# Bf16 products that nobody reads in TensorE's longer gaps of a fused attention and product-key layer

## The chip, the cores and the metric

The kernel runs on one core of a Trainium2 chip. The metric is the device time of one execution in microseconds (us), as the median of several runs. Each core has five engines with instruction lists of their own that meet only in semaphores: TensorE (PE in the profile; its weight loads are PEld), VectorE (DVE), ScalarE (ACT), GpSimd (POOL) and SyncE (SP), which issues the DMAs here. TensorE writes to PSUM, eight banks of 128 partitions by 512 fp32 values. TensorE's clock is granted at one of two levels, 2.4 GHz (1.00 in the profile) or 1.2 GHz (0.50).

## The reference

```python
h = patches(x) @ tok_w.T + b                      # [32, 16, 128]
h = concatenate([h, txt], axis=1)                 # [32, 93, 128]
h = h + attn(layernorm(h))
h = h + ffn(layernorm(h))

def attn(h):            # linear attention, a running sum over the 32 steps of axis 0
    q, k = elu(h @ Wq.T) + 1, elu(h @ Wk.T) + 1;  v = h @ Wv.T      # 8 heads of 64
    for each step: state += v k^T;  out = state q
    return layer_norm(h + (0.125 * out) @ Wo.T, ln_gamma, ln_beta)

def ffn(h):             # product keys: 8 heads, 16 of 64 keys for each half query
    q = layer_norm(h @ Wq.T + bq)                 # over each head's 64
    s0, s1 = l2norm(q0) @ l2norm(keys0).T, l2norm(q1) @ l2norm(keys1).T
    top 16 of each; top 16 of their 256 sums; fi = ix0 + ix1; w = softmax(sums)
    return sum over heads and k of gelu(h . down[fi]) * w * up[fi]
```

Since `fi` is a sum of two indices under 64, only the first 128 rows of `down` and `up` are ever used.

## The kernel before

**Tiles.** The 93 positions by 32 steps are cut into 24 tiles of 128 tokens (4 positions by 32 steps): tiles 0 to 19 from the text, 20 to 23 from the image patches. A tile goes through every step below. The steps of a tile are functions with the tile's number as argument, and each engine has a hand-written list of calls, in which steps of some eight tiles are interleaved. Every step waits on semaphores of the steps it needs (`wait_ge`) and raises its own. On TensorE `empty(pe, prior)` waits besides until the step named last in the call has released the PSUM bank that is written: `hn2T_ps(22, "yn", 23)` waits for `hn2` of tile 22 and for `yn` of tile 23.

**A tile's way.** ScalarE normalizes (`hn`). TensorE transposes (`hnT_ps`, L332) and ScalarE copies (`hnT`). `qk_ps` (L338, 8 fp32 products of 128 columns into both `wide` banks), ScalarE's `neg`, `pos`, `exp` and GpSimd's `qk` (L2192) give queries and keys; `v_ps` (L345) the values. `at_ps` (L351, two bf16 products of 512 columns that lay the causal mask down, and L355), ScalarE's `at`, `ot_ps` (L364), `ot`, and `attn_ps` (L371, L373) are the attention. VectorE's `ln2s` (L1600) to `nm2_`, ScalarE's `yn`, GpSimd's `yg` and `h2`, VectorE's `ln3s` to `nm3_` and ScalarE's `hn2` make the second normalized input, which `hn2T_ps` (L379) transposes. `qc_ps` (L384, L386), `sq`, `var_ps` (L394), `sigma`, `vTa_ps` (L401) and `vTb_ps` (L407) make the centred queries; `norms_ps` (L423, L424, eight pairs of products of 2 and 4 columns) their norms; `scores_ps` (L415, 4 fp32 products of 256 columns) the key scores, which ScalarE copies (`scores`, L990).

VectorE then finds the best 16 of 64 in 16 lists (`topa`, `resta`, `topb`, `idxa`, `idxb`, L1651 to L1671), GpSimd builds 52 sums for each head (`cells`), VectorE the best 16 of these (`besta`, L1726, `brest`, `bestb`, `blast`), ScalarE the exponentials (`ctexp`, L1008). `kt1`, `kt2`, `kt3` (L444 to L459) with ScalarE's `ktA1`, `ktA2`, `ktA3` (L1035) transpose indices and weights. `one_hot` (L1764 to L1771, 39 VectorE instructions) makes bf16 one-hot matrices, and `hist1`, `hist2` (L466, 32 products of 48 columns each) the weights of the 128 expert rows, which ScalarE copies (`hs1`, `hs2`, L1040). `inner_ps` (L430, L432), `gelu`, GpSimd's `gs1`, `gs2`, `gate`, and `out_ps` (L485, L487), `outc` and a store end the tile. `one_hot(t)` overwrites what `hist1(t-1)` and `hist2(t-1)` read, and waits for both.

**Lists.** Tiles 13 to 22 are a loop on each engine (TensorE: `for i in range(13, 23)`, 20 calls); before and behind it the calls stand one by one. In the loop TensorE's turn `i` has `norms_ps(i-3)`, `at_ps(i-1)`, `hist1(i-7)`, `kt2(i-6)`, `ot_ps(i-1)`, `scores_ps(i-3)`, `attn_ps(i-1)`, `hn2T_ps(i-2)`, `hist2(i-7)`, `hnT_ps(i)`, `kt3(i-6)`, `qc_ps(i-2)`, `qk_ps(i)` and seven more, in this order.

**PSUM.** `wide` (2 banks): queries, keys, attention, scores. `mid`: values, `ot_ps`, `qc_ps`. `small`: transposes, `attn_ps`, norms, `out_ps`. `fourth`: `vTa_ps`, `inner_ps`. `fifth`: `kt1` to `kt3`, and small products at the start. `hist` (2 banks): the histograms, and the patch embedding at the start.

Of the kernel before, what the change touches and what calls it, by code (L numbers as in the profile page):

```python
# [67 lines left out]
def build(nc, xT, txt, identity, causal, centre, ind8, ind4, headmask, chunksel, tok_wT, tok_b, wqkT, wvT, woT, gamma,  # L68
          beta, ffn_wq, ffn_bq, ln_g, ln_b, keys, downT, up, groupsel, grouplow, out):
    with ExitStack() as ctx:  # L70
# [13 lines left out]
        ident_bf = sb("ident_bf", [P, P], BF16)  # L84
# [174 lines left out]
        def _(pe):  # L259
            mm = nc.tensor.matmul  # L260

            def wc(*prior):
                pe.wait_ge(S["ld_ffn"], 16 * len(FFN_LOADS))
                for c in range(CH):
                    last = mm(hist[:, 0, c * P:(c + 1) * P], fwq[:, c, :], cen[:], start=True, stop=True)
                last.then_inc(S["wc"], 1)
# [62 lines left out]
            def hnT_ps(t, *prior):  # L329
                pe.wait_ge(S["hn"], t + 1)  # L330
                empty(pe, prior)
                nc.tensor.transpose(small[:, 0, :], hns[:], ident[:]).then_inc(S["hnT_ps"], 1)  # L332
# [14 lines left out]
            def at_ps(t, *prior):  # L347
                pe.wait_ge(S["qk"], t + 1)
                empty(pe, prior)
                for b in range(2):  # L350
                    mm(wide[:, b, :], ident_bf[:], mask_bf[:].rearrange("p c i -> p (c i)"), start=True, stop=False,  # L351
                       skip_group_check=True)
                for h in range(NH):
                    r = DH * (h % 2)
                    last = mm(wide[:, h % 2, (h // 2) * P:(h // 2 + 1) * P], qks[r:r + DH, CH + h // 2, :],  # L355
                              qks[r:r + DH, h // 2, :], start=False, stop=True, skip_group_check=True)
                last.then_inc(S["at_ps"], 1)
# [10 lines left out]
            def attn_ps(t, *prior):  # L368
                pe.wait_ge(S["ot"], t + 1)
                empty(pe, prior)  # L370
                mm(small[:, 1, :], ident[:], hns[:], start=True, stop=False)  # L371
                for c in range(CH):
                    last = mm(small[:, 1, :], ots[:, c, :], wo[:, c, :], start=False, stop=(c == CH - 1))  # L373
                last.then_inc(S["attn_ps"], 1)
# [44 lines left out]
            def norms_ps(t, *prior):  # L419
                pe.wait_ge(S["vsq"], t + 1)  # L420
                empty(pe, prior)
                for c in range(CH):
                    mm(small[:, 3, 2 * c:2 * c + 2], sqs[:, c, :], i8[:, 0, 0:2], start=True, stop=True)  # L423
                    last = mm(small[:, 3, 8 + 4 * c:12 + 4 * c], vsqs[:, c, :], i4[:], start=True, stop=True)  # L424
                last.then_inc(S["norms_ps"], 1)
# [78 lines left out]
            ot_ps(0, "v", 0)  # L504
            pe.wait_ge(S["ld_wo"], 16)
            attn_ps(0, "hnT", 0)
            hnT_ps(1, "yn", 0)
            kT()
            b2()
# [33 lines left out]
            var_ps(1, "hn2T", 1)  # L543
            vTb_ps(1)
            at_ps(2, "pos", 2)
            norms_ps(1, "sigma", 1)
            ot_ps(2, "sq", 1)
            attn_ps(2, "ngm", 1)
            scores_ps(1, "at", 2)
            hnT_ps(3, "yn", 2)  # L550
            qk_ps(3, "scores", 1)
            conv2()
            conv3()
            v_ps(3, "ot", 2)
            hn2T_ps(2, "hnT", 3)
            at_ps(3, "pos", 3)
            ot_ps(3, "v", 3)
            pe.wait_ge(S["idbf"], 1)
            pe.wait_ge(S["set_pool"], 1)
# [11 lines left out]
            v_ps(4, "sq", 2)  # L571
            scores_ps(2, "pos", 4)
            hist2(0, "tokc", 0)
            at_ps(4, "scores", 2)
            hn2T_ps(3, "ngm", 2)
            pe.wait_ge(S["wgc"], 1)
# [17 lines left out]
            hnT_ps(5, "yn", 4)  # L594
            qk_ps(5, "scores", 3)
            v_ps(5, "ot", 4)
            out_ps(1, "hnT", 5)
            inner_ps(2, "gelu", 1)
            hn2T_ps(4, "outc", 1)
# [56 lines left out]
            vTa_ps(7, "vsq", 6)  # L656
            qk_ps(9, "scores", 6)
            norms_ps(6, "hnT", 9)
            v_ps(9, "sq", 7)
            var_ps(7, "ngm", 6)  # L660
            at_ps(9, "neg", 9)
# [2 lines left out]
            scores_ps(7, "at", 9)  # L664
            attn_ps(9, "sigma", 7)
            kt1(4, "ktA3", 3)
            kt2(4)
            hnT_ps(10, "yn", 9)
            qk_ps(10, "scores", 7)
# [32 lines left out]
            ot_ps(11, "v", 11)  # L702
            scores_ps(9, "at", 11)
            attn_ps(11, "ngm", 9)
            hn2T_ps(10, "yn", 11)
            hist2(5, "hs1", 5)
            hnT_ps(12, "hn2T", 10)
# [10 lines left out]
            for i in range(13, 23):  # L718
                norms_ps(i - 3, "outc", i - 9)
                at_ps(i - 1, "pos", i - 1)  # L720
                hist1(i - 7, "hs2", i - 8)
                kt2(i - 6)
                ot_ps(i - 1, "v", i - 1)
                scores_ps(i - 3, "at", i - 1)
                attn_ps(i - 1, "ngm", i - 3)
                hn2T_ps(i - 2, "yn", i - 1)
                hist2(i - 7, "hs1", i - 7)
                hnT_ps(i, "hn2T", i - 2)
                kt3(i - 6)
                qc_ps(i - 2, "ot", i - 1)  # L730
                qk_ps(i, "scores", i - 3)
                var_ps(i - 2, "hnT", i)
                vTa_ps(i - 2, "gelu", i - 8)
                out_ps(i - 8, "sigma", i - 2)
                vTb_ps(i - 2)
                v_ps(i, "sq", i - 2)
                kt1(i - 5, "ktA3", i - 6)
                inner_ps(i - 7, "vT", i - 2)
            norms_ps(20, "outc", 14)
            kt2(17)  # L740
            at_ps(22, "pos", 22)
            ot_ps(22, "v", 22)
            scores_ps(20, "at", 22)
            attn_ps(22, "ngm", 20)
# [5 lines left out]
            qk_ps(23, "scores", 20)  # L750
            out_ps(15, "hn2T", 21)
            qc_ps(21, "ot", 22)
            var_ps(21, "outc", 15)
            v_ps(23, "sq", 21)
            vTa_ps(21, "gelu", 15)
            kt1(18, "ktA3", 17)
            vTb_ps(21)
            at_ps(23, "neg", 23)
            norms_ps(21, "sigma", 21)
            kt2(18)  # L760
# [1 line left out]
            hist1(17, "hs2", 16)  # L762
            inner_ps(16, "vsq", 21)
            ot_ps(23, "v", 23)
            attn_ps(23, "ngm", 21)
            hist2(17, "hs1", 17)
            hn2T_ps(22, "yn", 23)
            qc_ps(22, "ot", 23)
            vTa_ps(22, "gelu", 16)
# [7 lines left out]
            norms_ps(22, "outc", 16)  # L777
            hist1(18, "hs2", 17)
            inner_ps(17, "vsq", 22)
            kt3(19)  # L780
            hn2T_ps(23, "ngm", 22)
            qc_ps(23, "sq", 22)
            vTa_ps(23, "gelu", 17)
# [2 lines left out]
            kt1(20, "ktA3", 19)  # L786
            vTb_ps(23)
            out_ps(17, "sigma", 23)
            norms_ps(23, "outc", 17)
            hist2(19, "hs2", 18)  # L790
            kt2(20)
            hist1(19, "hs2", 19)
            kt3(20)
            scores_ps(23, "scores", 22)
            inner_ps(18, "vT", 23)
            hist2(20, "hs1", 19)
            out_ps(18, "ngm", 23)
            hist1(20, "hs2", 20)
            inner_ps(19, "gelu", 18)
            out_ps(19, "outc", 18)  # L800
            inner_ps(20, "gelu", 19)
            kt1(21, "ktA3", 20)
            inner_ps(21, "gelu", 20)
            kt2(21)
            kt3(21)
            out_ps(20, "outc", 19)
            kt1(22, "ktA3", 21)
            kt2(22)
            kt3(22)
            hist1(21, "hs1", 20)  # L810
            hist2(21, "hs1", 21)
            inner_ps(22, "gelu", 21)
            kt1(23, "ktA3", 22)
            kt2(23)
            kt3(23)
            hist2(22, "hs2", 21)
            hist1(22, "hs2", 22)
            out_ps(21, "outc", 20)
            hist1(23, "hs1", 22)
            hist2(23, "hs1", 23)  # L820
            inner_ps(23, "gelu", 22)
# [685 lines left out]
        def _(dve):  # L1507
# [214 lines left out]
            def besta(t):  # L1722
                dve.wait_ge(S["cells"], t + 1)
                reuse(dve, S["ctexp"], t)
                for h in range(NH):
                    last = V.max(ctop[:, h, 0:8], cell[:, t % 2, 0, h, :])  # L1726
                last.then_inc(S["besta"], 1)
# [457 lines left out]
        def _(pool):  # L2185
# [7 lines left out]

            def yg(t):
                pool.wait_ge(S["yn"], t + 1)
                G.tensor_tensor(ygs[:], yns[:], gam[:], ALU.mult).then_inc(S["yg"], 1)  # L2196

            def h2(t):
# [4 lines left out]
            def shd(t):  # L2203
                pool.wait_ge(S["topb0"], t + 1)
                pool.wait_ge(S["topb1"], t + 1)
                G.tensor_tensor(under[:], top[:], top[:, :, 0:1].broadcast_to([P, LISTS, TOPK]),
                                ALU.subtract).then_inc(S["shd"], 1)

# [20 lines left out]
            def sz(t):  # L2229
                pool.wait_ge(S["sel"], t + 1)  # L2230
                pool.wait_ge(S["zr"], t + 1)
                G.tensor_tensor(szs[:], sels[:], zr[:].rearrange("p (h o) -> p h o", o=1).broadcast_to([P, NH, NCELL]),  # L2232
                                ALU.mult).then_inc(S["sz"], 1)

# [22 lines left out]

            def gs2(t):
                pool.wait_ge(S["gs1"], t + 1)
                f = hs[:, t % 2].rearrange("p s i t -> p s (i t)")  # L2260
                G.tensor_tensor(gs[:, 1], gs[:, 0], f[:, 2], ALU.add).then_inc(S["gs2"], 1)

# [255 lines left out]
```

## Time and profile before

| | |
|---|---|
| median of 3 runs | 744.22 us (744.1 to 746.3) |
| the profiled execution | 744.44 us, its span 742.7 us |
| mean granted TensorE clock | 0.878 |
| TensorE busy | 597.1 us, 80% of the span |
| VectorE busy | 654.0 us, 88% |
| ScalarE busy | 513.5 us, 69% |
| GpSimd busy | 338.7 us, 46% |
| chain that ended last | VectorE 46%, TensorE 36%, ScalarE 9%, issue 5%, GpSimd 3% |

The span runs from the first to the last instruction of the program; the execution's own time has 1.7 us more around it. Busy time is what the profiler records of each engine's instructions; TensorE's are pipelined, so a group of its products overlaps the next. A row of the timeline gives start, length, engine, line, operation, tiles, shape and count, and in brackets how long the engine was idle before it and what ended that. A fp32 product appears as two records.

### The profile page before, as it was taken

What the parts mean: (1) busy time and instruction counts of PE and PEld (TensorE: products, weight loads), DVE (VectorE), ACT (ScalarE), POOL (GpSimd) and SP (SyncE); (2) the same over time, 40 slices, a digit from 0 to 9 for tenths busy, and PEclk for the clock granted to TensorE, in tenths of its full rate; (3) what the DMA queues carried; (4) which work ended last, traced back from release to release, by engine and by line L of the source; (5) the groups of instructions that cost most, each with busy time, mean ns of one, the idle gap of its engine ahead of it and who ended that gap; (6) DMA issues with size and microseconds to landing.
All of it is one profiled execution on the core that took longest, in us unless ns stands there. A gap on an engine that the chain in (4) does not pass through costs nothing.

```text
span 742.7 us, 19197 instructions
## 1 busy us (share of the span) xinstructions
PE 597.1 (80%) x5319; PEld 492.2 (66%) x5342; DVE 654.0 (88%) x5536; ACT 513.5 (69%) x958; POOL 338.7 (46%) x470
## 2 busy tenths in 40 slices
PE   4798789778988888898898898898879787675664
PEld 3676678556767767687687777777667665564554
DVE  1547899999989999999999999999999989989952
ACT  4776775878777676878687787688688764555631
POOL 2113543545544335553653643654555434416434
PEclk9998999999898988989898898899999978766766
DMA  7300000000000000000000000000000000000000
GB/s 175 129 1 1 1 3 6 4 1 6 6 1 2 2 1 2 5 5 2 6 5 1 5 6 4 4 5 6 1 6 6 5 1 3 4 5 5 2 5 12
DMA packets 9925, 8.39 MB, mean 11 GB/s; under 512 B 2389, under 2 KB 8762, under 8 KB 9690
## 3 DMA queue, kind: packets, MB, share of 16 engines
q1 hardware_dynamic: 9818, 7.16, 3.6%
q8 instruction: 43, 0.70, 0.4%
q14 instruction: 64, 0.52, 0.2%
HBM read 5.63 MB, written 1.52 MB: 10 GB/s over the span
## 4 chain that ended last, share of the span: by engine, by line
DVE 46%; PE 36%; ACT 9%; issue 5%; POOL 3%; DMA 0%; SPq 0%; POOLq 0%; ACTq 0%; DVEq 0%
DVE ohlo L1768 7%; DVE idx L1671 6%; DVE idx L1666 5%; DVE rest L1656 5%; PE wide L338 4%; DVE top L1661 4%; DVE top L1651 4%; PE mid L386 4%; PE hist L466 4%; DVE clast L1746 3%; DVE wh L1771 3%; PE wide L415 3%; PE fourth L432 2%; DVE crest L1732 2%; DVE ctop L1739 2%
## 5 line engine op out<-in xcount | busy, mean ns | idle before, releaser
L2192 POOL TENSOR_TENSOR qks<-exs,poss 128x1024 f32<-128x1024 f32 x24 | 57.9, 2414 | 148.5 <-DVE wh L1771 84.1
L1768 DVE TENSOR_SCALAR ohlo<-kt 128x256 bf16<-128x256 bf16 x768 | 106.4, 234 | 0.0
L1666 DVE FIND_INDEX8 idx<-top,scs 128x8 uint32<-128x64 f32 x384 | 75.6, 217 | 0.0
L1671 DVE FIND_INDEX8 idx<-top,rest 128x8 uint32<-128x64 f32 x384 | 75.3, 218 | 0.0
L1656 DVE MATCH_REPLACE8 rest<-top,scs 128x64 f32<-128x64 f32 x384 | 75.2, 208 | 0.0
L466 PE MATMUL hist<-wh,ohlo 128*128 128x48 bf16 x1536 | 55.6, 195 | 20.9 <-ACT hs L1040 12.3
L2223 POOL TENSOR_TENSOR cell<-sv 128x64 f32<-128x64 f32 (+1 forms) x144 | 58.8, 443 | 29.7 <-issue 26.7
L466 PEld LDWEIGHTS hist<-wh,ohlo 128*128 128x128 bf16 x1536 | 52.1, 104 | 26.3 <-issue 13.1
L338 PE MATMUL wide<-hnTs,wqk 128*128 128x128 f32 x384 | 62.1, 330 | 3.6 <-ACT hnTs L913 3.6
L338 PEld LDWEIGHTS wide<-hnTs,wqk 128*128 128x128 f32 x384 | 59.3, 243 | 5.2 <-ACT hnTs L913 4.2
L1040 ACT ACTIVATE hs<-hist 128x384 f32<-128x384 f32 x96 | 41.3, 483 | 28.2 <-PE hist L466 28.2
L1651 DVE MAX8 top<-scs 128x8 f32<-128x64 f32 x384 | 52.6, 210 | 5.0 <-ACT scs L990 4.7
L415 PE MATMUL wide<-kbd,vTs 128*128 128x256 f32 x192 | 51.8, 417 | 2.5 <-ACT vTs L974 2.5
L1661 DVE MAX8 top<-rest 128x8 f32<-128x64 f32 x384 | 51.5, 209 | 0.0
L2196 POOL TENSOR_TENSOR ygs<-yns,gam 128x128 f32<-128x128 f32 x24 | 11.0, 460 | 77.6 <-ACT yns L948 77.6
L1771 DVE TENSOR_TENSOR wh<-kt,ohhi 128x1024 bf16<-128x1024 bf16 x72 | 45.3, 684 | 0.0
L415 PEld LDWEIGHTS wide<-kbd,vTs 128*128 128x128 f32 x192 | 37.8, 207 | 10.8 <-ACT vTs L974 3.2
L2232 POOL TENSOR_TENSOR szs<-sels,zr 128x416 f32<-128x416 f32 x24 | 21.2, 883 | 45.7 <-DVE zr L1756 29.9
L2256 POOL TENSOR_TENSOR gs<-hs 128x512 f32<-128x512 f32 x24 | 30.5, 1271 | 21.5 <-issue 11.8
L386 PE MATMUL mid<-hn2T_r,wcT 128*128 128x128 f32 x192 | 39.8, 371 | 0.0
L386 PEld LDWEIGHTS mid<-hn2T_r,wcT 128*128 128x128 f32 x192 | 34.0, 266 | 8.2 <-issue 8.2
L379 PE MATMUL small<-ident,hn2s 128*128 128x128 f32 x24 | 7.9, 329 | 38.7 <-ACT yns L948 32.1
(184 smaller groups left out, 1825.3 us busy)
## 6 DMA issues: line engine op xcount, KB each, us to landing
hs<-in_xT_dram SPq DMA_DIRECT2D x1, 1536.0 KB
out_dram<-out_sb SPq DMA_DIRECT2D x93, 16.0 KB, 1.5
h_all<-in_txt_dram SPq DMA_DIRECT2D x4, 240.0 KB, 4.9
wqk<-in_wqkT_dram SPq DMA_DIRECT2D x1, 512.0 KB, 3.7
wtok<-in_tok_wT_dram SPq DMA_DIRECT2D x1, 384.0 KB
h_all<-in_txt_dram SPq DMA_DIRECT2D x4, 64.0 KB, 2.1
wv<-in_wvT_dram SPq DMA_DIRECT2D x1, 256.0 KB, 4.4
fwq<-in_ffn_wq_dram SPq DMA_DIRECT2D x1, 256.0 KB
```

Source lines behind the costliest of these rows:

```text
L338: last = mm(wide[:, c // CH, (c % CH) * P:(c % CH + 1) * P], wqk[:, c * P:(c + 1) * P], hnTs[:], start=True, stop=True)
L386: last = mm(mid[:, c * P:(c + 1) * P], wcT[:, c, :], hn2T_r[:, t % RING, :], start=False, stop=True, skip_group_check=True)
L415: last = mm(wide[:, c // 2, (c % 2) * 256:(c % 2 + 1) * 256], vTs[:, c, :], kbd[:].rearrange("p a b -> p (a b)"), start=True, stop=True)
L466: last = mm(hist[:, g // 8, (g % 8) * 48:(g % 8) * 48 + 48], ohlo[:, c * NGRP + group].rearrange("p l q -> p (l q)"), wh[:].rearrange("p s ...
L1651: last = V.max(top[:, n, 0:8], scs[:, n, :])
L1656: last = V.match_replace(rest[:, n, :], top[:, n, 0:8], scs[:, n, :], LOW)
L1661: last = V.max(top[:, n, 8:16], rest[:, n, :])
L1666: last = V.max_index(idx[:, n, 0:8], top[:, n, 0:8], scs[:, n, :])
L1671: last = V.max_index(idx[:, n, 8:16], top[:, n, 8:16], rest[:, n, :])
L1768: V.tensor_scalar(ohlo[:, :, i, :], lo, i - MIDDLE, None, ALU.is_equal)
L1771: last = V.tensor_tensor(wh[:, s], k[:, 2 + s:3 + s].broadcast_to([P, HI, 2 * P]), ohhi[:], ALU.mult)
L2223: last = G.tensor_tensor(c[:, :, first:first + rows * cols].rearrange("p m (a b) -> p m a b", a=rows), lists[:, :, 0, a:a + rows].rearrang ...
```

## The change

The change adds a helper to TensorE's list and calls it at 38 places (28 written one by one, and one in the loop of ten turns):

```diff
+            def warm(n, bank, *prior):
+
+                empty(pe, prior)
+                for _ in range(n):
+                    mm(bank, ident_bf[:], mask_bf[:].rearrange("p c i -> p (c i)"), start=True, stop=True)
```

Each call waits until `prior` has released the bank, then issues `n` products of the bf16 identity (128x128) and the bf16 mask (128x512), each over the whole bank, which nothing reads: the next step in that bank starts a new sum. The operands are those of the first products of `at_ps`. The calls, each between the two steps named:

```diff
             attn_ps(0, "hnT", 0)
+            warm(7, wide[:, 0, :], "at", 0)
             hnT_ps(1, "yn", 0)
...
             at_ps(2, "pos", 2)
+            warm(4, fifth[:], "bclT", 0)
             norms_ps(1, "sigma", 1)
...
             hnT_ps(3, "yn", 2)
+            warm(4, fifth[:], "bclT", 0)
             qk_ps(3, "scores", 1)
...
             hn2T_ps(2, "hnT", 3)
+            warm(6, fifth[:], "bclT", 0)
             at_ps(3, "pos", 3)
+            warm(4, fifth[:], "bclT", 0)
             ot_ps(3, "v", 3)
...
+            warm(4, fifth[:], "ktA3", 0)
             at_ps(4, "scores", 2)
...
+            warm(5, fifth[:], "ktA3", 1)
             out_ps(1, "hnT", 5)
...
+            warm(8, fifth[:], "ktA3", 3)
             v_ps(9, "sq", 7)
...
+            warm(3, hist[:, 0, :], "hs1", 3)
             kt2(4)
...
             attn_ps(11, "ngm", 9)
+            warm(10, fourth[:], "gelu", 4)
             hn2T_ps(10, "yn", 11)
...
                 attn_ps(i - 1, "ngm", i - 3)
+                warm(10, fourth[:], "gelu", i - 8)
                 hn2T_ps(i - 2, "yn", i - 1)
...
             at_ps(22, "pos", 22)
+            warm(7, hist[:, 0, :], "hs2", 15)
             ot_ps(22, "v", 22)
...
+            warm(5, fourth[:], "gelu", 15)
             var_ps(21, "outc", 15)
...
             vTb_ps(21)
+            warm(8, small[:].rearrange("p a b -> p (a b)"), "sigma", 21)
             at_ps(23, "neg", 23)
...
             ot_ps(23, "v", 23)
+            warm(4, wide[:, 0, :], "scores", 21)
             attn_ps(23, "ngm", 21)
             hist2(17, "hs1", 17)
+            warm(18, wide[:, 0, :], "scores", 21)
             hn2T_ps(22, "yn", 23)
...
             inner_ps(17, "vsq", 22)
+            warm(4, mid[:], "sq", 22)
             kt3(19)
+            warm(20, mid[:], "sq", 22)
             hn2T_ps(23, "ngm", 22)
...
             out_ps(17, "sigma", 23)
+            warm(10, wide[:, 0, :], "scores", 22)
             norms_ps(23, "outc", 17)
...
             kt3(20)
+            warm(5, mid[:], "sq", 23)
             scores_ps(23, "scores", 22)
             inner_ps(18, "vT", 23)
+            warm(18, mid[:], "sq", 23)
             hist2(20, "hs1", 19)
...
             inner_ps(19, "gelu", 18)
+            warm(16, mid[:], "sq", 23)
             out_ps(19, "outc", 18)
...
             inner_ps(21, "gelu", 20)
+            warm(4, mid[:], "sq", 23)
             kt2(21)
...
             out_ps(21, "outc", 20)
+            warm(17, mid[:], "sq", 23)
             hist1(23, "hs1", 22)
```

Left out are five calls of 3, 4 or 5 products into `mid` around `kt2` and `kt3` of tiles 21 to 23.

On VectorE and GpSimd five steps get one more wait each, for a step of the tile before that reads what they overwrite, on a semaphore of their own engine:

```diff
 besta(t):   dve.wait_ge(S["cells"], t + 1); reuse(dve, S["ctexp"], t)
+            reuse(dve, S["brest"], t)
 yg(t):      pool.wait_ge(S["yn"], t + 1)
+            reuse(pool, S["h2"], t)
 shd(t):     ...
+            reuse(pool, S["shm"], t)
 sz(t):      ...
+            reuse(pool, S["wn"], t)
 gs2(t):     pool.wait_ge(S["gs1"], t + 1)
+            reuse(pool, S["gate"], t)
```

## Rows read from the trace of the kernel before

**Rows 1.** The page: granted TensorE clock in 40 slices, tenths.
```profile
PEclk9998999999898988989898898899999978766766
```

**Rows 2.** Windows, three stages: busy us (instructions), clock, DMA share, GB/s.
```profile
core 0: us, PE busy (x) PEld busy (x) DVE busy (x) ACT busy (x) POOL busy (x), PEclk, DMA share, GB/s
0.00:80.00 80.00, 59.01 (x408) 48.20 (x411) 38.54 (x294) 51.60 (x88) 17.13 (x31) 0.94 0.26 71
80.00:600.00 520.00, 443.87 (x4070) 365.22 (x4089) 504.98 (x4340) 396.70 (x739) 261.07 (x357) 0.91 0.02 4
600.00:742.70 142.70, 94.24 (x846) 78.82 (x844) 110.46 (x904) 65.16 (x133) 60.48 (x82) 0.72 0.02 5
```

**Rows 3.** The same view, stretches around falls of the clock.
```profile
25.70:29.10 3.40, 1.44 (x12) 1.00 (x10) 1.73 (x7) 2.09 (x6) 0.63 (x2) 1.00 0.00 0
254.00:257.80 3.80, 3.12 (x50) 2.88 (x46) 3.80 (x39) 3.07 (x7) 3.07 (x5) 1.00 0.01 2
257.80:261.20 3.40, 3.40 (x15) 2.63 (x14) 3.40 (x34) 0.58 (x2) 1.87 (x4) 0.50 0.01 2
614.90:619.00 4.10, 0.00 (x0) 0.00 (x0) 4.10 (x37) 1.93 (x6) 2.27 (x3) 1.00 0.01 2
643.50:650.30 6.80, 6.43 (x55) 5.48 (x54) 5.63 (x56) 3.69 (x7) 2.86 (x4) 0.50 0.01 2
```

**Rows 4.** VectorE's waits from 600 us on: total, times, longest.
```profile
DVE ohhi L1764 <- PE hist L466: 7.9, 2, 4.2
DVE top L1651 <- ACT scs L990: 3.5, 2, 2.0
DVE ohhi L1764 <- ACT kt L1035: 3.0, 1, 3.0
DVE ctop L1726 <- ACT cte L1008: 1.4, 1, 1.4
DVE ohhi L1764 <- issue: 1.2, 1, 1.2
```

**Rows 5.** The timeline, TensorE: start, length, and idle time before.
```profile
20.34 0.59 PE L351 MATMUL wide<-mask_bf,ident_bf 128*128 128x512 bf16 x2 [1.45 <-POOL qks L2192]
...
40.01 0.38 PE L351 MATMUL wide<-mask_bf,ident_bf 128*128 128x512 bf16 x1 [0.55 <-POOL qks L2192]
...
448.11 0.30 PE L379 MATMUL small<-ident,hn2s 128*128 128x128 f32 x1 [2.47 <-ACT yns L948]
...
603.89 3.62 PE L415 MATMUL wide<-kbd,vTs 128*128 128x256 f32 x8
...
630.78 1.99 PE L415 MATMUL wide<-kbd,vTs 128*128 128x256 f32 x8 [0.85 <-ACT vTs L974]
...
632.83 0.28 PE L423 MATMUL small<-i,sqs 128*128 128x2 f32 x2
...
643.15 0.45 PE L379 MATMUL small<-ident,hn2s 128*128 128x128 f32 x1 [4.72 <-DVE norm L1640]
...
657.20 0.56 PE L423 MATMUL small<-i,sqs 128*128 128x2 f32 x2 [2.54 <-ACT out_sb L1063]
...
660.18 0.57 PE L424 MATMUL small<-i,vsqs 128*128 128x4 f32 x2
...
717.27 0.96 PE L466 MATMUL hist<-wh,ohlo 128*128 128x48 bf16 x32 [1.50 <-ACT hs L1040]
...
727.91 1.46 PE L466 MATMUL hist<-wh,ohlo 128*128 128x48 bf16 x32 [4.13 <-DVE wh L1771]
```

**Rows 6.** The timeline, ScalarE and VectorE, waits for TensorE.
```profile
32.78 1.02 ACT L917 ACTIVATE negs<-wide 128x1024 f32<-128x1024 f32 x1 [1.04 <-PE wide L338]
...
71.33 0.30 DVE L1600 BATCH_NORM_STATS2 stats<-small 128x6 f32<-128x128 f32 x1 [1.72 <-PE small L373]
...
75.26 1.11 DVE L1651 MAX8 top<-scs 128x8 f32<-128x64 f32 x8 [0.81 <-ACT scs L990]
...
208.62 0.30 DVE L1600 BATCH_NORM_STATS2 stats<-small 128x6 f32<-128x128 f32 x1 [1.58 <-PE small L373]
```

More of the change, by code:

```diff
@@ L803, in _ @@
             inner_ps(21, "gelu", 20)
+            warm(4, mid[:], "sq", 23)
             kt2(21)
             kt3(21)
+            warm(4, mid[:], "sq", 23)
             out_ps(20, "outc", 19)
             kt1(22, "ktA3", 21)
+            warm(3, mid[:], "sq", 23)
             kt2(22)
             kt3(22)
+            warm(5, mid[:], "sq", 23)
             hist1(21, "hs1", 20)
@@ L813, in _ @@
             kt1(23, "ktA3", 22)
+            warm(3, mid[:], "sq", 23)
             kt2(23)
             kt3(23)
+            warm(5, mid[:], "sq", 23)
             hist2(22, "hs2", 21)
```

## The prediction

> **What bounds the kernel now.** I read the page's digits of the granted TensorE clock first, since the change aims at TensorE's gaps: nines and eights up to the last sixth, then sevens and sixes [rows 1]. The table of three stages says who is busy where. From 80 to 600 us VectorE works 505.0 of 520 us (97%) while TensorE works 85% at a mean clock of 0.91: VectorE is the bound there, and a faster TensorE gives nothing but the waits that VectorE still has. In the first 80 us VectorE works 48%, in the last 142.7 us 77% and the clock is 0.72 [rows 2]. So what the change can win lies at the two ends.
>
> Next I looked at what TensorE did before its clock fell. From 25.7 to 29.1 us it was busy 1.44 of 3.4 us at full clock, from 614.9 to 619 not at all, and behind both stands half clock. But from 254 to 257.8 it was busy 3.12 of 3.8 us, much of it with the two- and four-column products of `norms_ps`, and from 257.8 the clock was at half too [rows 3]. So half clock follows gaps, and it also follows stretches that the page counts as busy.
>
> Last, VectorE's own waits in the last 142.7 us: 7.9 us for `hist` products, 3.5 for the copied scores, 3.0 for `ktA3`, 1.4 for `ctexp`, 1.2 ahead of an `ohhi` with no releaser named. That is 17.0 us of VectorE's idle time; behind them is a tail of some 13 us in which VectorE has finished (the final `hist1` starts at 727.91) [rows 4, 5].
>
> **What a fill costs.** A product of 128x512 bf16 takes 0.38 us alone, and two take 0.59 us together, so each further one costs 0.21 us at full clock; its weight load runs beside the product ahead of it [rows 5]. At half clock I take twice that, 0.42 us, because an equal group, `scores_ps`, goes from 1.99 to 3.62 us [rows 5]. There are 28 calls outside the loop with 211 products and 10 in it with 100: 311 products, 65 us of TensorE's time at full clock and 131 at half. Each call waits for a release that the engine behind it has passed earlier (of `gelu`, `scores`, `sq`, `bclT`, `ktA3`), so I cost that wait at nothing; its cover is that these ScalarE steps stand well ahead in ScalarE's list.
>
> The fills stand ahead of waiting instructions, so the question is whether they are longer than the gap. In the loop `hn2T_ps` waits 2.47 us for `yn` in the row shown (eleven rows like it, 2.47 to 2.63); ten products are 2.1 us: they fit. Ahead of `hn2T_ps(23)` the gap is 4.72 us and twenty products are 4.2; ahead of the last `hist1` it is 4.13 and seventeen are 3.6; ahead of `norms_ps(23)` 2.54 and 2.1 [rows 5]. All fit at full clock and none at half. What is queued behind a fill that overruns is the whole of TensorE's list, and behind that the chain `hn2T`, `qc_ps`, `sq`, `var_ps` in the loop and the last histograms at the end.
>
> **What the clock gives back.** Term by term; "full" below supposes that the fill ahead keeps the clock.
>
> A, first tile: `qk_ps(1)` at 29 us runs wholly at half clock; ScalarE waits 1.04 us for it before `neg(1)` at 32.78 [rows 3, 6]. ScalarE is busy up to that wait, so the gain ends there: 1.0 us.
>
> B, 66 to 75 us: VectorE waits 1.72 us for `attn_ps(2)` and 0.81 us for the scores of tile 1 [rows 6], both behind `ot_ps(2)`, `attn_ps(2)` and `scores_ps(1)` at half clock. The scores group alone gives 1.6 us back (3.62 to 1.99), the others more, so both waits close: 2.5 us.
>
> C, 80 to 600 us: VectorE is idle 15 us of 520, but most of that is not TensorE's. The largest wait for TensorE is 1.58 us at 208.62 [rows 2, 6]. Between nothing and some 4 us I take 1.5.
>
> D, the scores waits of the tail (3.5 us) and the 1.2 us ahead of `one_hot(19)`: one of the first lies behind `norms_ps(21)` and `scores_ps(21)`, the latter 1.6 us too long; `norms_ps` in eight groups takes 3.4 us at half clock (657.20 to the end of the one at 660.18) with 0.56 us for its first pair, against 0.28 for a pair at full clock [rows 5], so 1.7 more. All of the 4.7 us goes.
>
> E, `ktA3(20)`, 3.0 us: behind it is TensorE's chain from 643.15 (`hn2T_ps(23)`, `qc_ps`, `vTa_ps`, `hist2`, `var_ps`) and `norms_ps(23)`, nearly all at half clock. From 643.5 to 650.3 TensorE is busy 6.4 us at half clock [rows 3], and `norms_ps` takes its 3.4; half of both is 4.9, more than 3.0: all goes.
>
> F, `ctexp`, 1.4 us, behind `out_ps(19)` and `inner_ps(20)` at half clock: all goes.
>
> G, the 7.9 us for histograms: each half takes 1.46 us at half clock and 0.96 at full [rows 5]. Between two `one_hot` calls lie two halves and two ScalarE copies of them, and the copies stay. Three or four halves by 0.5 us: 2.0.
>
> H, the end behind 727.9: two halves, an inner product and an output product, with GpSimd's three long operations between: 1.5.
>
> The tail is D 4.7 + E 3.0 + F 1.4 + G 2.0 + H 1.5 = 12.6 us, if the clock held everywhere. It won't: the row from 254 to 257.8 has half clock behind a busy stretch of such products, the tail has `norms_ps` and the histograms closer together than any other stage, and no fill stands inside them. I take four fifths, 10.0. The bounds are 4 us (only waits with a long fill directly ahead) and 12.6.
>
> **The added waits** on VectorE and GpSimd name a semaphore that the same engine's earlier instruction has raised long before (`brest(t-1)` before `besta(t)`, `h2(t-1)` before `yg(t)`). No row shows one; the nearest is the 1.2 us of idle time with no releaser named, the only such time among all the waits that VectorE's list already has in the tail [rows 4]. So they cost 1.2 us at most and nothing at least. I take nothing: on both engines the awaited step ends at least one other step earlier.
>
> **Sum.** 1.0 + 2.5 + 1.5 + 10.0 = 15.0 us. The profiled execution took 744.44 us, 1.74 beyond its span of 742.7 and 0.2 over the median of 744.22, so 744.4 - 15.0 = 729.4.
>
> A rule gives another figure. The Trainium skill (TensorE: Matmul & The Clock Gate, section "HAM oscillation — how this bites in real kernels") reckons the penalty as the throttled time by one minus 1.2/2.4. The three stages hold about 183 us at half clock, so by the rule it would be 91 us, and the time 653. The trace does not bear that out: VectorE alone works 654.0 us (the three stages together), and in the middle it waits for TensorE hardly at all.
>
> **Rivals.**
> Full gain: the clock holds nearly everywhere, and C gives 3 to 4 us as well. 1.0 + 2.5 + 3.5 + 12.6 + a little = 20 to 21 us, 724. For it: the longest idle stretches are just those filled. Against: the rows from 254 to 261.2 [rows 3]. Chance 0.14.
>
> Small gain: `norms_ps` and the histograms decide. The clock falls behind them whatever stands before, each fall lasts into the next chain, and the tail keeps only 2 to 4 us of its 12.6, the first 80 us about 2. That is 4 to 8 us, near 738. For it: half clock from 257.8 behind a busy TensorE [rows 3]. Chance 0.24. The Trainium skill (same page, Part 1) says that in modelling the ramp penalty is below 1% of a typical span, which here would be at most 7.4 us, so 737 or more; the tail's waits of 17.0 us [rows 4] speak for more than that.
>
> No change (within 0.3%, 2.2 us, about what a measurement of this kernel tells apart): the waits that close at one place open at the next, as ScalarE's chain of table loads and copies comes late instead. For it: ScalarE's copies stand in every histogram wait. Against: D and E have ScalarE idle, waiting for TensorE. 743.5. Chance 0.05.
>
> Slower: the long fills run at half clock. Ten products then take 4.2 us in 2.5, seventeen 7.1 in 4.1, twenty 8.4 in 4.7: 1.7, 3.0 and 3.7 us too long. With the other three long fills of the tail (18, 18 and 16 products) at 3 us each that is about 17 us of TensorE's time, and some 14 of it on the chain. Against gains of 3.5 in front that is 755; it ends slower from the point where two such overruns reach VectorE and nothing of D to H comes in. Against it: where TensorE idled before a fall [rows 3], it now works, and the fall should not come. Chance 0.05.
>
> **Range and chances.** The forecast's own range is 726 to 735 (tail 6.5 to 12.6, C from nothing to 3), chance 0.52. Taking in the full gain and most of the small one, 722.5 to 739 holds a little over 8 in 10. Faster by over 0.3% are the forecast, the full gain and nearly all of the small gain: 0.89. Same 0.06, slower 0.05.
>
> **What would show it.** In the profile after: the clock digits of the last ten slices at 9 instead of 6 and 7; VectorE's waits for `scs`, `ktA3` and `ctexp` in the tail gone and the two for `hist` shortened by half a microsecond a half; TensorE's waits on L379 near nothing, with the fills ending ahead of `yn`; `qk_ps(1)` at 2 us; VectorE's busy time unchanged near 654. The prediction is wrong if the tail's clock stays below 0.85, if fill products appear at 0.42 us spacing in front of `hn2T_ps` or `hist1`, or if VectorE's idle time ahead of `besta` grows.

## The result and the profile after

The changed kernel takes 739.47 us as the median of 17 runs (737.91 to 743.67); the kernel before, in 17 runs, 744.22 (739.65 to 749.76). The ratio is 0.9933, with a 95% interval of 0.9912 to 0.9955: faster by 4.9 us, a third of the 15.0 that were predicted, and just above the upper end of the range (739.0). The profiled execution took 738.51 us with a span of 736.7, 6.0 less than the span before. The ratios here and below come from the runs in the fast state alone, so they are not always the quotient of the two medians beside them.

The page of the changed kernel, against [rows 1]:

```profile
PE 646.4 (88%) x5653; PEld 500.3 (68%) x5653; DVE 654.6 (89%) x5536; ACT 512.9 (70%) x958; POOL 338.4 (46%) x470
...
PEclk9998999999999879989889889889889898699987
```

TensorE is recorded busy 49 us more. The last eight slices stand mostly at 8 and 9 instead of 6 and 7, but in slices 5 to 32 there are as many eights as before (eleven). The same three stages as in [rows 2]:

```profile
0.00:80.00 80.00, 61.87 (x433) 48.61 (x433) 40.23 (x306) 52.64 (x89) 17.09 (x31) 0.96 0.25 71
80.00:600.00 520.00, 474.52 (x4226) 372.09 (x4225) 502.50 (x4317) 393.69 (x737) 259.89 (x357) 0.92 0.02 4
600.00:736.70 136.70, 110.03 (x998) 79.62 (x996) 111.84 (x917) 66.53 (x135) 61.45 (x83) 0.88 0.02 5
```

The clock rose from 0.72 to 0.88 in the last stage, and in the middle, where over a hundred fill products were added, from 0.91 to 0.92. VectorE's waits in the tail, which answer to [rows 4]:

```profile
DVE ohhi L1800 <- PE hist L472: 6.1, 2, 3.4
DVE top L1686 <- ACT scs L1025: 3.2, 1, 3.2
```

The 3.0, 1.4 and 1.2 us are gone, the histograms' 7.9 are 6.1, and the two waits for scores that made 3.5 us have given way to a single one of 3.2 us for another tile.

Since VectorE's list is the same in both kernels, the start of the same instruction in both traces gives the lead of the changed kernel at any point. `ln2s(1)` starts at 46.13 us before and 44.97 after: a lead of 1.2 us. At the top values of tile 7 it is 4.1 us (211.41 and 207.28). At `ln2s(22)`, the end of the loop, it has turned into a lag of 1.5 us (580.19 and 581.73). At `one_hot(23)` it is a lead of 6.1 us (720.86 and 714.75). So between tile 7 and the end of the loop 5.7 us went, and the tail gave 7.7. Not all of the 5.7 can be the loop's: from `ln2s(10)` to `ln2s(11)`, ahead of the loop's first fill, the lead already falls from 4.2 to 2.1 us.

### The profile page after: what moved, and what is told of

It reads as the page before. It is cut to its first block, busy times and chain, and to the rows that moved or that the text cites. A ratio compares the mean times of both kernels' runs of the same rounds, so it can differ in the third digit from the quotient of the medians.

```text
span 736.7 us, 19887 instructions
## 1 busy us (share of the span) xinstructions
PE 646.4 (88%) x5653; PEld 500.3 (68%) x5653; DVE 654.6 (89%) x5536; ACT 512.9 (70%) x958; POOL 338.4 (46%) x470
## 4 chain that ended last, share of the span: by engine, by line
DVE 43%; PE 22%; issue 12%; ACT 12%; POOL 6%; POOLq 0%; ACTq 0%; DVEq 0%
DVE idx L1701 7%; DVE rest L1691 7%; DVE top L1686 5%; DVE ohlo L1804 5%; PE wide L421 4%; POOL qks L2228 4%; DVE idx L1706 4%; PE wide L361 3%; DVE top L1696 3%; PE hist L472 3%; PE mid L370 3%; DVE ctop L1762 3%; DVE crest L1768 2%; DVE wh L1807 2%; ACT L962 2%
## 5 line engine op out<-in xcount | busy, mean ns | idle before, releaser
L472 PE MATMUL hist<-wh,ohlo 128*128 128x48 bf16 x1536 | 52.1, 191 | 11.2 <-ACT hs L1075 6.9
L472 PEld LDWEIGHTS hist<-wh,ohlo 128*128 128x128 bf16 x1536 | 48.5, 101 | 17.5 <-issue 10.3
L344 PE MATMUL wide<-hnTs,wqk 128*128 128x128 f32 x384 | 51.9, 293 | 2.8 <-ACT hnTs L948 2.7
L344 PEld LDWEIGHTS wide<-hnTs,wqk 128*128 128x128 f32 x384 | 48.8, 206 | 4.5 <-ACT hnTs L948 3.5
L421 PE MATMUL wide<-kbd,vTs 128*128 128x256 f32 x192 | 49.8, 405 | 1.5 <-ACT vTs L1009 1.5
L361 PEld LDWEIGHTS wide<-qks 64*128 64x128 f32 x384 | 32.3, 250 | 14.7 <-issue 14.7
L970 ACT ACTIVATE atm<-wide 128x1024 f32<-128x1024 f32 x24 | 24.5, 1022 | 24.6 <-PE wide L361 24.6
L1025 ACT ACTIVATE scs<-wide 128x1024 f32<-128x1024 f32 x24 | 24.5, 1022 | 21.1 <-PE wide L421 14.8
```

Of the source, the lines that this page charges most:

```text
L344: last = mm(wide[:, c // CH, (c % CH) * P:(c % CH + 1) * P], wqk[:, c * P:(c + 1) * P], hnTs[:], start=True, stop=True)
L421: last = mm(wide[:, c // 2, (c % 2) * 256:(c % 2 + 1) * 256], vTs[:, c, :], kbd[:].rearrange("p a b -> p (a b)"), start=True, stop=True)
L472: last = mm(hist[:, g // 8, (g % 8) * 48:(g % 8) * 48 + 48], ohlo[:, c * NGRP + group].rearrange("p l q -> p (l q)"), wh[:].rearrange("p s ...
```

## Where the loop's time went

`ln2s(t)` is VectorE's first step behind `attn_ps(t)`. Between 270 and 595 us, nearly all in the loop (its first `ln2s` is `ln2s(12)`, at 310 us), the kernel before and then the changed kernel (length of the stretch, busy us and instructions of the five engines, clock, DMA share, GB/s):

```profile
270.00:595.00 325.00, 280.83 (x2605) 233.30 (x2616) 318.56 (x2748) 254.92 (x471) 166.81 (x228) 0.89 0.02 4
```

```profile
270.00:595.00 325.00, 304.52 (x2705) 237.88 (x2706) 314.43 (x2725) 250.85 (x466) 166.13 (x228) 0.88 0.02 4
```

The clock's mean is nearly the same. VectorE's waits in this stretch, before and after (total, times, longest):

```profile
DVE normr L1647 <- ACT normv L983: 3.9, 8, 0.9
DVE floor_n L1634 <- PE small L424: 1.8, 5, 0.4
DVE stats L1600 <- PE small L373: 0.6, 1, 0.6
```

```profile
DVE stats L1635 <- PE small L379: 10.2, 11, 1.5
```

6.3 us have become 10.2, and they are others: before, VectorE waits for the `norm` rows and for a root that ScalarE takes of them, after, for `attn_ps`. A turn of the kernel before, around 415 us, in the timeline of TensorE:

```profile
411.03 0.38 PE L351 MATMUL wide<-mask_bf,ident_bf 128*128 128x512 bf16 x1
...
411.33 1.16 PE L355 MATMUL wide<-qks 64*128 64x128 f32 x16
...
414.07 1.09 PE L364 MATMUL mid<-atm,vs 128*64 128x128 f32 x16 [0.45 <-ACT atm L935]
...
423.07 2.08 PE L386 MATMUL mid<-hn2T_r,wcT 128*128 128x128 f32 x8
...
424.94 3.62 PE L338 MATMUL wide<-hnTs,wqk 128*128 128x128 f32 x16
```

The attention (`at_ps` L351 and L355, `ot_ps` L364) runs at full clock; behind the `yn` gap `qc_ps` (L386) and `qk_ps` (L338) run at half, `qk_ps` in 3.62 us. The same turn of the changed kernel, where L266 is the fill, L357 and L361 are `at_ps`, L472 `hist1`, L370 `ot_ps`, L385 `hn2T_ps` and L344 `qk_ps`:

```profile
407.73 1.03 PE L357 MATMUL wide<-mask_bf,ident_bf 128*128 128x512 bf16 x2 [0.69 <-POOL qks L2228]
...
408.69 2.08 PE L361 MATMUL wide<-qks 64*128 64x128 f32 x16
...
410.70 1.46 PE L472 MATMUL hist<-wh,ohlo 128*128 128x48 bf16 x32
...
412.52 1.51 PE L370 MATMUL mid<-atm,vs 128*64 128x128 f32 x16
...
416.91 2.32 PE L266 MATMUL fourth<-mask_bf,ident_bf 128*128 128x512 bf16 x10
...
419.65 0.30 PE L385 MATMUL small<-ident,hn2s 128*128 128x128 f32 x1 [0.42 <-ACT yns L983]
...
422.39 1.95 PE L344 MATMUL wide<-hnTs,wqk 128*128 128x128 f32 x16
```

The fill does nearly what it was costed at: ten products in 2.32 us (2.1 were taken), and `hn2T_ps` waits 0.42 us for `yn` where it waited 2.5. `qk_ps` now takes 1.95 us. But half clock comes in another place: `at_ps` takes 2.08 us instead of 1.16, `hist1` 1.46. It follows `norms_ps` and the wait for GpSimd's `qks`, a place where the clock held in the turn before the change.

Half clock at `qc_ps` costs VectorE something too. ScalarE's list has the copy of `qc_ps` (L966) ahead of the root (L983); the copy waits 1.95 us for the slow products, and VectorE's `normr` 0.47 us for the root:

```profile
425.18 0.60 ACT L966 ACTIVATE sqs<-mid 128x512 f32<-128x512 f32 x1 [1.95 <-PE mid L386]
425.68 0.21 ACT L983 ACTIVATE normv<-norm 128x16 f32<-128x16 f32 x1
```

```profile
425.92 0.26 DVE L1647 RECIPROCAL normr<-normv 128x16 f32<-128x16 f32 x1 [0.47 <-ACT normv L983]
```

Another 0.35 us go in this turn when `floor_n` waits for `norms_ps`. In the changed kernel both waits are gone and one of 0.8 to 0.9 us for `attn_ps` stands there. So a turn takes nearly the same time with half clock at either place. From one `ln2s` to the next, before and after:

```profile
418.44 0.29 DVE L1600 BATCH_NORM_STATS2 stats<-small 128x6 f32<-128x128 f32 x1
...
445.69 0.29 DVE L1600 BATCH_NORM_STATS2 stats<-small 128x6 f32<-128x128 f32 x1
```

```profile
417.11 0.30 DVE L1635 BATCH_NORM_STATS2 stats<-small 128x6 f32<-128x128 f32 x1 [0.87 <-PE small L379]
...
444.43 0.30 DVE L1635 BATCH_NORM_STATS2 stats<-small 128x6 f32<-128x128 f32 x1 [0.84 <-PE small L379]
```

These are 27.25 and 27.32 us. What differs in the two traces is how many turns are slow. From `ln2s(12)` to `ln2s(22)` five of the ten turns before take 27.2 us or more and the others 26.3 to 27.0, while all ten after take 27.3 to 28.0; in sum 270.1 and 274.3 us. But kernels whose loop has no fill differ as much among themselves: 271.2 us in front_only, 272.4 in tail_only, 273.1 in ends_only and 273.4 in waits_only (all described below). So one pair of traces does not say how much of these 4.2 us is the fills'; the runs below have to.

## The experiments

The experiments were run in three sets. The kernel before took 745.32 us in the first (17 runs), 746.01 in the second (28 runs) and 746.93 in the third (11 runs). Each ratio is to the runs of before in its own set.

**The ends alone.** The changed kernel less one line:

```diff
-                warm(10, fourth[:], "gelu", i - 8)
```

> The changed kernel without the ten fills of the loop; the 28 others stay. Theory A (the loop's fills move half clock onto the attention steps, for which VectorE then waits): the loop runs as in the kernel before, VectorE's waits for attn_ps between 270 and 595 us fall from 10.2 us to under 3, and the time is 733 to 736, ratio 0.987 to 0.991 to the kernel before. Rival B (the fills' own time on TensorE makes the attention late, whatever the clock): the same time, 733 to 736. Rival C (the loop's loss comes from the added waits or from how the first part shifts the loop): no gain over the changed kernel, 738.5 to 740.5.

736.15 us, ratio 0.9885 (0.9845 to 0.9925), 8.6 us faster than before: without the loop's fills the change would have been worth over 3 us more. The interval overlaps that of the changed kernel, which was run in another set, but five of the six runs (735.24 to 738.33) lie below the lowest of its 17 (737.91). VectorE's waits in the loop are again of the old kind:

```profile
DVE normr L1681 <- ACT normv L1017: 4.5, 10, 0.5
DVE floor_n L1668 <- PE small L430: 3.6, 9, 0.5
```

C falls; A and B both stand.

**The loop's fills alone.** All other `warm` calls left out.

> The changed kernel with the ten fills of the loop alone; the 28 others are left out. A and B: the loop's loss stands alone, 747 to 750, ratio 1.004 to 1.008, with VectorE waiting about 0.9 us for attn_ps in each turn. C: like the kernel before, 744.

748.44 us, ratio 1.0070 (1.0040 to 1.0099): the ten fills make the kernel slower, by 5.2 us after the ratio and by 3.1 between the medians. That this is near the 5.7 of the pair of traces is chance, as 2.0 of those went ahead of the first of these fills. The waits for `attn_ps` are there without any fill outside the loop:

```profile
DVE stats L1607 <- PE small L379: 8.3, 8, 2.1
```

**The same time with few columns.** In the loop, instead of ten products of 512 columns:

```diff
-                warm(10, fourth[:], "gelu", i - 8)
+                narrow(76, fourth[:], "gelu", i - 8)   # mm(bank[:, 0:8], ident_bf[:], mask_bf[:, 0, 0:8], ...)
```

> The changed kernel with the loop's ten products of 512 columns replaced by 76 products of 8 columns in the same place, about the same 2.1 us of TensorE's time. A: they do not keep the clock as the wide ones do, half clock stays where the kernel before has it (behind the yn gap, at qc_ps and qk_ps), VectorE waits little for attn_ps in the loop, 733 to 737. B: TensorE loses the same time at the same place, VectorE waits 0.9 us in each turn as in the changed kernel, 739 to 741. C: 739 to 740.

735.82 us, ratio 0.9882 (0.9842 to 0.9921), not told apart from the kernel with no fill in the loop (736.15). The timeline of TensorE, with the narrow products as L272:

```profile
415.80 2.04 PE L272 MATMUL fourth<-mask_bf,ident_bf 128*128 128x8 bf16 x76
...
418.48 0.30 PE L391 MATMUL small<-ident,hn2s 128*128 128x128 f32 x1 [0.63 <-ACT yns L989]
...
420.70 2.08 PE L398 MATMUL mid<-hn2T_r,wcT 128*128 128x128 f32 x8
```

They take 2.04 us, TensorE is busy in the gap, and `qc_ps` (L398) behind it runs at half clock in 2.08 us as in the kernel before. VectorE's waits in the loop:

```profile
DVE normr L1688 <- ACT normv L1024: 3.4, 8, 0.5
DVE floor_n L1675 <- PE small L436: 2.2, 6, 0.4
DVE stats L1641 <- PE small L385: 1.1, 2, 0.8
```

So B falls: about the same time on TensorE at the same place costs nothing that shows. What costs is what only the wide products do, and what the traces show of that is that they hold the clock in this gap and half clock comes elsewhere. Of the 1.1 us for `stats` 0.8 are at `ln2s(11)`, ahead of the loop's first fill.

**Both gaps.** If half clock only moves, the next place can be filled too, in front of `at_ps`, where TensorE waits for `qks`:

```diff
                 norms_ps(i - 3, "outc", i - 9)
+                warm(3, hist[:, 0, :], "hs2", i - 8)
                 at_ps(i - 1, "pos", i - 1)
```

> The changed kernel with three more products in each turn of the loop, ahead of at_ps, behind norms_ps, where TensorE waits 0.7 us for qks. A: half clock at at_ps, hist1 and ot_ps goes, VectorE's waits for attn_ps in the loop fall under 3 us, mean clock between 270 and 595 us over 0.97, time 731 to 735. B: 30 more products make it later, 740 to 744. C: 739 to 740.

728.57 us, ratio 0.9767 (0.9720 to 0.9814): 17 us faster than before, 11 more than the changed kernel, with more fill, not less. The loop's clock and VectorE's waits there:

```profile
270.00:595.00 325.00, 300.11 (x2792) 231.34 (x2817) 324.21 (x2812) 258.91 (x482) 172.43 (x233) 0.97 0.02 4
```

```profile
DVE stats L1636 <- PE small L379: 0.7, 2, 0.5
```

0.97 and 0.7 us. Two starts of `ln2s`, of the same tiles as above:

```profile
414.22 0.28 DVE L1636 BATCH_NORM_STATS2 stats<-small 128x6 f32<-128x128 f32 x1
...
440.48 0.28 DVE L1636 BATCH_NORM_STATS2 stats<-small 128x6 f32<-128x128 f32 x1
```

They lie 26.26 us apart instead of 27.25, and nine of the ten turns take 26.3 to 26.4. So a slow turn of the kernel before lost one microsecond to the clock, in its waits for `norm` rows and their roots; over its ten turns, half of them slow, it was 6.5 us in the two traces (270.1 and 263.6).

**The second gap alone.** The same without the `warm(10, ...)` line.

> loop_two_gaps without the ten products of the yn gap: in the loop only the three ahead of at_ps stay. Theory A: half clock stays behind the yn gap, on qc_ps and qk_ps, as in ends_only, where VectorE loses 0.8 us a turn (waits for norm rows and their root), so about ends_only, 734.5 to 737. Rival D (the three products ahead of at_ps make the whole gain of 8 us of loop_two_gaps by themselves): 728 to 730.

736.91 us, ratio 0.9879 (0.9846 to 0.9911), as predicted by A and like ends_only; D falls. The gap at `at_ps` filled and the one at `yn` open leaves the old waits:

```profile
DVE normr L1682 <- ACT normv L1018: 7.2, 9, 0.9
DVE stats L1635 <- PE small L379: 0.3, 1, 0.3
```

So neither fill gains anything in the loop alone (nothing for the second, 3 to 5 us lost for the first), and both together gain 8.

**The front, the tail and the added waits, each by itself.**

> The changed kernel with the first ten fills alone (tile 0 up to the loop); those of the loop and of the tail are left out. The profiled executions put VectorE 3.7 to 4.1 us ahead at 208 us. If that gain is the fills' and is carried through: ratio 0.994 to 0.996, about 3 to 4 us. Rival: it is where the clock's fall happens to come in one execution, or the loop swallows it: within 1 us of the kernel before.

> The changed kernel with the 18 fills behind the loop alone. If parts add up: ends_only (ratio 0.9885, 8.6 us) less the front, so 5 to 8 us, ratio 0.989 to 0.993. Rival, that the tail's gain depends on when the tail comes: under 3 us.

> The kernel before with the five added waits and no fill. Costed at nothing: ratio 0.998 to 1.002. Rival: each wait holds VectorE up, up to 1.2 us in all, ratio 1.0016.

Front 743.47 us, ratio 0.9986 (0.9951 to 1.0021): no gain that can be told, though one of up to 3.6 us is not excluded. Tail 737.87, ratio 0.9897 (0.9865 to 0.9930), 7.7 us. Waits 746.45, ratio 0.9998 (0.9962 to 1.0034), nothing, as costed. The parts add up within their intervals: -1.0 - 7.7 + 5.2 = -3.5 us, against -4.9 for the whole.

**Three more places, then a fourth.** To loop_two_gaps were added, in more_gaps:

```diff
-            warm(4, fifth[:], "bclT", 0)
+            warm(6, fifth[:], "bclT", 0)
             norms_ps(1, "sigma", 1)
...
-            warm(4, wide[:, 0, :], "scores", 21)
+            warm(12, wide[:, 0, :], "scores", 21)
             attn_ps(23, "ngm", 21)
...
             kt3(18)
+            warm(8, hist[:, 0, :], "hs2", 17)
             vTb_ps(22)
```

> loop_two_gaps with three more places: six instead of four products ahead of norms_ps(1), where half clock still follows from 65 us; twelve instead of four ahead of attn_ps(23), where TensorE waits 1.9 us for ots; and eight new ones ahead of vTb_ps(22), where it waits 1.8 us for sigma and half clock follows at once. Theory A, that what decides is on which steps half clock falls: the 2.5 us at 70 us and the 3.2 us wait for the scores of tile 22 go, together 4 to 6 us less than loop_two_gaps (728.6), 722.5 to 724.5. Rival: the falls only move on to the next steps that VectorE waits for, as in the loop of the changed kernel: 727 to 730.

728.03 us (719.32 to 730.78), ratio 0.9728 (0.9667 to 0.9789). The 3.2 us wait for the scores of tile 22 is gone in its trace, as A had it, but the median is not told apart from loop_two_gaps; the size A gave (4 to 6 us) did not come. The two waits near 70 us are gone too, but VectorE's wait for `norms_ps` ahead of them is 4.52 us there instead of 2.96, and from `ln2s(1)` to `ln2s(3)` the trace has 43.5 us against 44.5 in the changed kernel: 1.0 us of the 2.5. In three_gaps, besides:

```diff
+            warm(9, wide[:, 0, :], "pos", 11)
             at_ps(11, "pos", 11)
```

> more_gaps with nine products ahead of at_ps(11), just before the loop, where TensorE waits 2.5 us for qks and half clock follows. A: a further 1 to 2 us less than more_gaps (728.0): 725 to 727.5. Rival: this fall lies on steps that VectorE does not wait for: 727.5 to 729.

726.57 us (723.17 to 728.94), ratio 0.9732 (0.9694 to 0.9770), the lowest median measured, 20 us under the kernel before in its own set; between it and the two before it the intervals do not decide. Its stages and its waits in the tail:

```profile
0.00:80.00 80.00, 61.74 (x418) 48.90 (x418) 36.52 (x283) 50.20 (x86) 17.13 (x31) 0.91 0.26 71
80.00:600.00 520.00, 474.93 (x4380) 366.56 (x4380) 511.72 (x4419) 398.16 (x745) 263.19 (x360) 0.97 0.02 4
600.00:725.90 125.90, 98.75 (x921) 68.27 (x915) 103.78 (x837) 62.18 (x129) 57.94 (x79) 0.93 0.02 5
```

```profile
DVE ohhi L1803 <- PE hist L472: 8.2, 2, 5.0
DVE ctop L1765 <- issue: 0.7, 1, 0.7
```

What VectorE still waits for in the tail is hardly more than the histograms between the last `one_hot` steps.

**The changed kernel again,** beside these two:

> The changed kernel once more, beside the two others on one chip. All theories: 738.5 to 741, ratio 0.991 to 0.996.

739.63 us, ratio 0.9906 (0.9872 to 0.9940).

## Why the prediction was wrong

The direction was right and the size was not. Step by step, in the order of the sum:

A (1.0 us) came as predicted, 1.2: `ln2s(0)` starts at 26.53 and 26.51 us in the two traces, and the wait of 1.04 us at `neg(1)` is gone. It belongs to executions in which half clock first comes at `qk_ps(1)`; in the trace of changed_again it comes at 19.3 us, ahead of every fill, and `ln2s(1)` starts at 48.33.

B (2.5 us) did not come. VectorE's two waits, which answer to two rows of [rows 6]:

```profile
70.39 0.30 DVE L1635 BATCH_NORM_STATS2 stats<-small 128x6 f32<-128x128 f32 x1 [1.94 <-PE small L379]
...
74.09 1.11 DVE L1686 MAX8 top<-scs 128x8 f32<-128x64 f32 x8 [0.58 <-ACT scs L1025]
```

1.94 and 0.58 us, 2.5 as before. The fill of four products ahead of `norms_ps(1)` was there and the clock still was at half from 65 to 72 us. I had supposed that a fill ahead of a stretch keeps the clock through it, and allowed for the contrary only in the tail. With six products there instead of four, in more_gaps, `ot_ps` and `attn_ps` behind `norms_ps` ran at full clock.

C (1.5 us) is the step that failed, and by the most: in the traces the middle gave 3.0 us up to tile 7 and took 5.7 from there to the end of the loop, 4.2 us off the term, and in the runs of loop_only the ten fills of the loop, which were to give something or nothing, cost 3 to 5. The prediction read "VectorE is the bound there, and a faster TensorE gives nothing but the waits that VectorE still has", took a gain from zero up, and so had no loss in it. Two things were wrong in it. First, I asked of each fill only whether it is longer than its gap. It is not; the runs with narrow products show that its time is free. I did not ask where half clock would come once it no longer came behind the `yn` gap, and on which steps VectorE waits. Before, it lay on `qc_ps` and `qk_ps`; after, on `at_ps`, `hist1` and `ot_ps`, and VectorE waited for `attn_ps` in every turn. That the second place is dearer is not shown: a slow turn takes 27.3 us with either. The traces have more slow turns with the fill (all ten in the changed kernel and seven in loop_only, against five before), and loop_only took 64.5 us from `ln2s(21)` to `ln2s(23)`, where the last filled turn ends, against 60.2 in the kernel before; how the 3 to 5 us of the runs divide between these stays open. Second, I set aside VectorE's idle time in the loop as "not TensorE's", as its rows name ScalarE's root. That root stands in ScalarE's list behind the copy of `qc_ps`, which waits for `qc_ps` at half clock, and with both gaps filled the wait vanishes. So the middle held both a loss and a gain (8 us, with both gaps filled) larger than the term.

D to G came out in this pair of traces where they were costed. The waits for the scores of tiles 21 and 23 and ahead of `one_hot(19)` gave 4.9 us (4.7 predicted), E 3.1 (3.0), F 1.2 (1.4), G 1.6 (2.0). G is no saving that stays: in more_gaps and three_gaps, which have a higher clock, the same waits are 7.9 and 8.2 us. Against them stands a new wait of 3.2 us, and H gave nothing. The timeline of TensorE in the changed kernel's tail:

```profile
611.26 0.70 PE L377 MATMUL small<-hns,ident 128*128 128x128 f32 x2 [1.90 <-ACT ots L974]
...
624.70 1.78 PE L413 MATMUL fourth<-sigmas,bh 33*128 33x128 f32 x8 [1.79 <-ACT sigmas L1005]
...
631.82 3.69 PE L421 MATMUL wide<-kbd,vTs 128*128 128x256 f32 x8 [0.85 <-ACT vTs L1009]
...
717.49 5.38 PE L266 MATMUL mid<-mask_bf,ident_bf 128*128 128x512 bf16 x17
...
722.71 0.96 PE L472 MATMUL hist<-wh,ohlo 128*128 128x48 bf16 x32
```

Filling the gaps ahead of `hn2T_ps(22)` brought half clock to the next one that was left open: TensorE waits 1.79 us for `sigma` at 624.70, and `scores_ps(22)` at 631.82 takes 3.69 us where the row of [rows 5] at 630.78 had 1.99. With the groups between them, which are slow as well, that makes nearly all of the 3.2 us; in more_gaps, where eight products fill the gap ahead of `vTb_ps(22)`, the wait is gone. And H: the seventeen products took 5.38 us, not 3.6, since half clock had come at the histograms ahead of them, and the last `hist1` started at 722.71, 0.9 us behind VectorE's end at 721.77. This is the mechanism of the "slower" rival, once and small. In sum the tail gave 7.5 us where I took 10.0: of the 12.6 that a clock held everywhere would give, three fifths and not four. Two readings were off beside this and moved no term by more than 0.1 us: behind VectorE's end the kernel before has nearly 15 us, not some 13, and `norms_ps(23)` took 3.55 us, not 3.4.

The "small gain" rival (4 to 8 us, near 738, chance 0.24) was nearest in time. Its mechanism, half clock behind `norms_ps`, is the one that acted in B and in the loop, though not whatever stands ahead: six products ahead of `norms_ps(1)` and three behind it in the loop held the clock. And the rival put the loss in the tail and in the first 80 us, and not in the loop, so its number was near partly by luck. The Trainium skill (TensorE: Matmul & The Clock Gate, Part 1) puts the ramp penalty below 1% of a typical kernel span, and speaks there of the slow stretch at a kernel's start. The prediction read it as a bound on all that half clock costs, which gave 737 or more. The changed kernel stayed above that, but three_gaps, with more fills and the same work otherwise, is at 0.9732 (0.9694 to 0.9770): half clock cost the kernel before about 2.7%, not counting what half clock three_gaps still has. For that reading of the sentence the measurement decides.

"Same" and the full gain did not come. The added waits cost nothing, as costed.

## What to carry to other kernels

Filling a gap does not only raise the clock, it can decide which step runs at half clock next: list for each candidate place who waits for the steps behind it. In this loop one gap filled gained nothing or lost, and both filled gained 8 us; so try the gaps of a turn together as well as singly. Fill with wide products: ten of 512 columns held the clock here, the same time in narrow ones did not. And where another engine seems to be the bound, look behind its small waits for the slow-clock step that feeds them, also through a third engine's list: here they were worth up to a microsecond a turn.

## What the hardware showed

A TensorE that the profile counts as busy can still lose its clock. From 415.80 on TensorE was busy with 76 products of 8 columns for 2.04 us, and the group behind them ran at half clock as if the gap had been left open; ten products of 512 columns in 2.3 us kept it. `norms_ps` is another case: the stretch with it in [rows 3] is busy 3.12 of 3.8 us, and half clock follows.

Executions of one kernel differ, and the longer ones have the lower mean clock. The kernel before took from 739.65 to 749.76 us in the 17 runs beside the changed kernel; in the first set of experiments its run of 739.94 us has a mean granted clock of 0.883 and that of 748.02 us one of 0.860. Where half clock falls differs too: the first tile's `ln2s`, ahead of every fill, started at 26.5 us in its trace but at 28.2 to 29.0 in those of front_only, tail_only, more_gaps and three_gaps. In that of front_only `at_ps(0)` (L361 there) takes 2.08 us from 21.39 on, at half clock, where the kernel before has 1.16 us. A gain of 4 us read off one pair of traces (the lead at tile 7) was 1.0 in the runs of front_only, with an interval that includes no gain. So leads of a few microseconds between two traces are to be checked by a run with that part alone. What puts half clock there in one execution and not in another was not tried.

The Trainium skill (TensorE: Matmul & The Clock Gate, section "A second HAM failure mode: psum-queue depth-cycling") tells of kernels in which short idling between groups of products makes the clock go to and fro. The trace agrees: in the turn shown, the gap of 2.5 us ahead of `hn2T_ps` is followed by 3.62 us for `qk_ps`, against 1.95 with the gap filled, and the clock falls and comes back again in each turn.
